# Attention in steps of two units on TensorE, with four exponential buffers

### What does this kernel compute?

```python
qkv = jnp.einsum('bsi,oi->bso', x, W_qkv)
Q, K, V = jnp.split(qkv, 3, axis=-1)
Q, K, V = (to_heads(Q), to_heads(K), to_heads(V))
Q, K = (apply_rope(Q), apply_rope(K))
scores = jnp.einsum('bhqd,bhkd->bhqk', Q, K) / jnp.sqrt(jnp.float32(d_k))
scores = jnp.where(causal, scores, -jnp.inf)
attn = jax.nn.softmax(scores, axis=-1)
out = jnp.einsum('bhqk,bhkd->bhqd', attn, V)
```

### What was edited?

TensorE now issues the scores of two units, then the value and sum products of the two units before them, and this order runs on over the ends of iterations: the scores of an iteration's first two units come ahead of the last two value and sum products of the iteration before. The exponential buffers are four instead of three. The score buffers stay two.

```diff
-            exp_b = [sbp(f"exp_b{i}", [128, 1024], BF16) for i in range(3)]
+            exp_b = [sbp(f"exp_b{i}", [128, 1024], BF16) for i in range(4)]
...
                 for it, (sl, j) in enumerate(ITERS):
-                    for n in range(NU[sl]):
+                    for n in range(0, NU[sl], 2):
                         scores(it, n)
-                        if n >= 2:
-                            av(it, n - 2)
-                    av(it, NU[sl] - 2)
-                    av(it, NU[sl] - 1)
+                        scores(it, n + 1)
+                        if it or n:
+                            pit, pn = (it, n - 2) if n else (it - 1, NU[ITERS[it - 1][0]] - 2)
+                            av(pit, pn)
+                            av(pit, pn + 1)
+                av(len(ITERS) - 1, NU[-1] - 2)
+                av(len(ITERS) - 1, NU[-1] - 1)
...
                         sc.wait_ge(s_sc, u + 1)
-                        if u >= 3:
-                            sc.wait_ge(s_av, u - 2)
-                        sc.activation(exp_b[u % 3][:].rearrange("p (e c) -> p e c", e=2)[:, :, 0:w],
+                        if u >= 4:
+                            sc.wait_ge(s_av, u - 3)
+                        sc.activation(exp_b[u % 4][:].rearrange("p (e c) -> p e c", e=2)[:, :, 0:w],
```

More of the change, by code:

```diff
@@ L432, in av @@
                                       v_run[bi][:, t * 128 + hh * 64:t * 128 + (hh + 1) * 64],
-                                      exp_b[u % 3][:, hh * 512 + off:hh * 512 + off + nc_],
+                                      exp_b[u % 4][:, hh * 512 + off:hh * 512 + off + nc_],
                                       tile_position=(0, hh * 64), **place)
@@ L492, in dve_attn @@
                             if d < 4:
-                                edge = exp_b[u % 3][:].rearrange("p (e c) -> p e c", e=2)[:, :, 0:128]
+                                edge = exp_b[u % 4][:].rearrange("p (e c) -> p e c", e=2)[:, :, 0:128]
                                 v.tensor_tensor(edge, edge, mask_e[:, :, d % 2, :],
@@ L497, in dve_attn @@
                                 w = WIDTH[sl][n]
-                                edge = exp_b[u % 3][:].rearrange("p (e c) -> p e c", e=2)[
+                                edge = exp_b[u % 4][:].rearrange("p (e c) -> p e c", e=2)[
                                     :, :, 0:w].rearrange("p e (r c) -> p e r c", r=2)[:, :, :, 0:128]
```

### What does the profiler show before the change?

One profiled execution on the slowest core, in us unless ns is written; L12 is line 12 of the kernel. 1 busy time (PEld: TensorE's weight loads), 2 busy tenths in 40 slices (PEclk: granted clock), 3 DMA queues, 4 the chain that ended last, 5 costly groups with the idle time before them and its releaser, 6 DMA issues.

```text
span 1131.4 us, 17808 instructions; the slowest of 8 cores (1120.8 to 1131.4 us)
## 1 busy us (share of the span) xinstructions
PE 950.6 (84%) x5800; PEld 351.3 (31%) x5800; DVE 285.1 (25%) x651; ACT 728.4 (64%) x915; POOL 49.0 (4%) x62
## 2 busy tenths in 40 slices
PE   5699999999847787788888888889988887688884
PEld 2244444444312222222222222222222223233331
DVE  1112432224612211111110110000000002466663
ACT  1133333332246688889899988999999994355554
POOL 2010022230000000000000000000000000000000
PEclk9899999999966699999999999999999998799997
DMA  9789666668552422333233224223223002033331
GB/s 138 142 145 197 161 159 158 164 162 177 140 110 71 105 84 85 84 89 95 61 97 86 61 80 121 56 65 77 80 80 79 1 1 75 22 106 96 112 112 75
DMA packets 51324, 113.53 MB, mean 100 GB/s; under 512 B 7075, under 2 KB 34979, under 8 KB 47268
## 3 DMA queue, kind: packets, MB, share of 16 engines
q1 hardware_dynamic: 44036, 88.11, 27.1%
q0 software_dynamic: 7200, 24.28, 13.6%
HBM read 107.29 MB, written 29.36 MB: 121 GB/s over the span
## 4 chain that ended last, share of the span: by engine, by line
PE 65%; ACT 13%; issue 10%; DVE 6%; DMA 4%; DVEq 0%; ACTq 0%; POOL 0%; SPq 0%; POOLq 0%
PE pSC L411 16%; PE pAV L431 15%; PE pKQ L236 13%; PE pC L251 10%; PE pSM L436 9%; ACT exp_b L467 9%; DMA w_v<-wvT 3%; ACT sq L619 2%; PE pF L592 1%; DVE exp_b L500 1%; DVE y L682 1%; DVE uf L705 1%; DVE uf L708 1%; ACT recb L456 1%; PE pO L569 1%
## 5 line engine op out<-in xcount | busy, mean ns | idle before, releaser
L467 ACT ACTIVATE exp_b<-pSC 128x1024 bf16<-128x1024 f32 (+1 forms) x576 | 514.4, 1012 | 69.8 <-PE pSC L411 69.1
L411 PE MATMUL pSC<-q_run,k_run 64*128 64x512 bf16 (+3 forms) x1280 | 221.7, 363 | 76.3 <-ACT exp_b L467 63.4
L431 PE MATMUL pAV<-exp_b,v_run 128*64 128x512 bf16 (+3 forms) x1280 | 240.0, 378 | 32.6 <-DVE exp_b L500 29.8
L436 PE MATMUL pSM<-exp_b,ones_v 128*64 128x512 bf16 (+3 forms) x1280 | 228.4, 360 | 0.0
L411 PEld LDWEIGHTS pSC<-q_run,k_run 64*128 64x128 bf16 x1280 | 66.2, 94 | 306.1 <-issue 303.5
L273 ACT CAST kraw<-pKQ 128x1024 bf16<-128x1024 f32 x48 | 48.6, 1012 | 127.7 <-PE pKQ L236 113.9
L431 PEld LDWEIGHTS pAV<-exp_b,v_run 128*64 128x64 bf16 x1280 | 75.2, 108 | 164.8 <-issue 159.3
L236 PE MATMUL pKQ<-x_T,w_k 128*128 128x512 bf16 x512 | 118.0, 385 | 9.5 <-DMA x_T<-x_kvT 9.5
L251 PE MATMUL pC<-w_v,x_T 128*128 128x512 bf16 x512 | 118.2, 385 | 8.7 <-DMA w_v<-wvT 8.7
L494 DVE TENSOR_TENSOR exp_b<-exp_b,maskb 128x256 bf16<-128x256 bf16 x128 | 37.4, 292 | 326.5 <-ACT exp_b L467 326.5
L592 PE MATMUL pF<-w_fT,xqT 128*128 128x512 bf16 x256 | 62.8, 402 | 37.5 <-DVE xqT L720 37.5
(11 more groups left out here) (69 smaller groups left out, 435.6 us busy)
## 6 DMA issues: line engine op xcount, KB each, us to landing
x_T<-x_kvT POOLq DMA_DIRECT2D x8, 1024.0 KB, 10.9
k_scr<-krot SPq DMA_DIRECT2D x32, 256.0 KB, 5.3
v_scr<-v_stg SPq DMA_DIRECT2D x8, 1024.0 KB, 6.2
k_run<-k_scr SPq DMA_DIRECT2D x32, 256.0 KB, 4.7
v_run<-v_scr SPq DMA_DIRECT2D x8, 1024.0 KB, 7.2
xo<-x_own SPq DMA_DIRECT2D x16, 512.0 KB, 5.4
out<-yout SPq DMA_DIRECT2D x16, 512.0 KB, 3.6
k_run<-k_scr SPq DMA_DIRECT2D x32, 192.0 KB, 4.1
```

Of the source, the lines that this page charges most:

```text
L411: m = te.matmul(pSC[u % 2][:, e * 512 + off:e * 512 + off + nc_], k_run[bi][r, t * 128:(t + 1) * 128], q_run[bi][r, c0:512], start=True, s ...
L431: te.matmul(pAV[it % 2][hh * 64:(hh + 1) * 64, c0:512], v_run[bi][:, t * 128 + hh * 64:t * 128 + (hh + 1) * 64], exp_b[u % 3][:, hh * 512 ...
L436: m = te.matmul(pSM[it % 2][hh * 64:(hh + 1) * 64, c0:512], ones_v[:], exp_b[u % 3][:, hh * 512 + off:hh * 512 + off + nc_], tile_position ...
L467: sc.activation(exp_b[u % 3][:].rearrange("p (e c) -> p e c", e=2)[:, :, 0:w], pSC[u % 2][:].rearrange("p (e c) -> p e c", e=2)[:, :, 0:w] ...
```

### What were the times without the change?

| What | Value |
|---|---|
| median of 3 runs | 1133.04 us |
| the profiled execution | 1132.9 us |
| its span on the slowest core (core 3) | 1131.4 us |
| TensorE busy | 950.6 us (84%) |
| ScalarE busy | 728.4 us (64%) |
| ScalarE busy from 740 to 940 us | 187.31 of 200 us |
| ScalarE busy from 340 to 420 us | 56.51 of 80 us |
| granted TensorE clock from 340 to 420 us | 0.75 of full speed |
| granted TensorE clock from 420 to 940 us | 0.99 to 1.00 |

### What happened to the run time?

New time over old: 0.9852, so faster.

The kernel took 1116.92 us (median of 4 runs) against 1133.84 us before: a ratio of 0.9852 with a 95% interval of 0.9824 to 0.9881, 1.5% faster. The profiled execution took 1115.8 us, with a span of 1114.3 us on its slowest core (core 1; before it was core 3). One of the four executions on either side, and one of four in some experiments, fell into a slower state with a lower clock on the cores of one die, so every ratio, and every time from here on, is that of the other executions: 1133.0 us before and 1115.8 us after.

What follows compares the result with a forecast made beforehand. The prediction took ScalarE's exponentials to bound attention. From 1133 us it subtracted 55 us for iteration ends and added 29 us for the loop in pairs, giving 1107 us, with 1083 to 1134 us in 8 cases of 10.

Steps and rivals of the forecast that it cites:

- ScalarE bounds attention: From about 340 to 940 us, ScalarE's exponentials set the pace of attention, one every 0.914 us.
- The ends of iterations give back 55 us: At iteration ends, ScalarE waits for scores behind masked last products; 55 us of its 69.1 us idle counted as gone.
- Pairs add a loop of 1.99 us: Inside every pair, from exponential through scores and products to exponential: 3.91 us per four units, 0.98 each against 0.914.
- The term that was mis-sized: Cost of the longer loop in pairs: 0.065 us for each of 448 full-width units, 29 us added.
- Fewer changes of tile shape help TensorE: On TensorE, two changes of tile shape per pair instead of four leave it room; no time was assigned.
- The fourth buffer keeps ScalarE from waiting for value products: A fourth exponential buffer spares ScalarE waits for value products but removes nothing of the loop; no time was assigned.
- The way to the other side: Loop costs 0.12 us a unit through masks and half-speed clock, ends return only 35 us: 1152 us; no separate chance given.

### Why was the prediction right in kind and 10 us too hopeful?

The change does two things. It groups TensorE's work in pairs, the scores of two units and then the value and sum products of two, where a unit is one block of 128 keys against 512 queries; and it runs this order on over the ends of the 32 iterations. The main cause, outright: it joins a gain of about 53 us at the ends and a loss of about 35 us from the pairs. With the order running over the ends of iterations and nothing else changed, the kernel took 1080.9 us instead of 1133.6. With the pairs put on top of that, which is the whole change, it took 1115.8 us. With the pairs and without the order over the ends it took 1176.0 us. The forecast was 1107 us in a range of 1083 to 1134 us.

**ScalarE bounds attention.** This was right. Ten exponentials in a row took 9.24 us before, one every 0.914 us, and in the kernel with the order over the ends alone 22 in a row, the last one narrower, took 20.03 us, the same pace. The Trainium skill, "ScalarE: Activation LUTs", section "What ACT_TABLE_LOAD costs", says that ACTIVATE instructions in a row overlap by about 93 ns; the trace is near it with 0.11 us, from 1.02 us for one and 0.914 us from one start to the next.

**The ends of iterations give back 55 us.** Nearly right: they gave 53 us by themselves. ScalarE's idle time behind score products fell from 69.1 to 11.9 us when only the order over the ends changed. Before, ScalarE waited 1.57 us at the end of a long iteration, because the scores of the next iteration stood behind the last two masked value and sum products. Now they stand ahead of them, and the waits at the end of such an iteration come to 0.5 to 0.7 us. The forecast gave no working for its 55 of 69.1 us and did not separate the clock, so some of the closeness is luck. The forecast also put 22.5 us of waiting into the eight short iterations of 6 units, but it read a stretch without the first of them; all eight had 24.9 us. Of the 53 us, 20 came in these eight and only 10 to 11 in each eight of the longer ones. In the window from 345 to 420 us the slowest core's granted TensorE clock was 0.75 before and 1.00 with the ends run over alone; before, TensorE stood idle there once for about 1.2 us and once for 0.9 us at most ends of an iteration, and with the ends run over for at most 0.8 us. The extra 10 us of the short iterations, an estimate from these differences, went with the clock; no run changes the clock alone.

**Pairs add a loop of 1.99 us.** The mechanism was right. It goes from the end of an odd exponential through the next odd scores, four value and sum products and the next even scores to an exponential. The trace has 2.01 us for it, and four exponentials take 3.94 us (forecast 3.91) instead of 3.66, in every kernel with this order and at least four exponential buffers. Three runs tie the loss to the order. With six exponential buffers and the sum products moved behind the next even scores, the same work took 1073.6 us and ScalarE's idle time behind scores was 5.8 us. With six exponential buffers and the order left alone, the ratio to the kernel before was 0.9873 against 0.9852 with four. With pairs alone the kernel was 42 us slower than before.

**The term that was mis-sized.** The forecast had 29 us for the loop, all of it in the 448 full-width units, and nothing for the last four units of each iteration, which are narrower or hold two key blocks. The pairs cost 35 us. Added up over the starts of all exponentials (mean of the eight cores), they lengthened the full-width units by 25 us and the last four by 9 us. The first figure is below the forecast although each loop was slightly longer, because the gap of 0.17 us stands before 85 full-width exponentials on the slowest core and not before every fourth of the 448. The second was missing: before the last exponential but one of most iterations ScalarE now waits 0.50 us, and in the short iterations 0.57 or up to 1.6 us, where the order over the ends alone has about 0.16 us. ScalarE's own times on the slowest cores show the loss again: against the kernel with the ends alone, its idle time behind scores is 30.5 us longer (42.4 - 11.9) and its busy time 7.0 us longer (521.9 - 514.9). The busy time grows because after each gap an exponential no longer overlaps the one before it. With 2 us less from the ends and 6 us more for the pairs, 1107 becomes 1115 us.

**Fewer changes of tile shape help TensorE.** True and worth nothing here. Inside a group of value and sum products the next one starts after 0.21 to 0.24 us; across a change of tile shape it takes 0.32 us. The Trainium skill, "TensorEngine Tiling (Array Packing)", section "Key Properties", says that switching the tiling mode drains TensorE, and these steps agree with it. The pairs halve the number of changes, about 0.1 us each. But TensorE was waiting for exponentials, and the kernel with twice as many changes per pair and a shorter loop was 42 us faster.

**The fourth buffer keeps ScalarE from waiting for value products.** Right: with three buffers in the paired order the kernel took 1158.9 us, ScalarE's gaps ended with a sum product instead of scores, and two exponentials took 2.21 us instead of 1.97.

**The way to the other side.** A loss of 54 us in the loop and only 35 us from the ends did not happen. With the pairs alone, where iterations kept their closed ends, the loss was 42 us instead of 35, and the full-width units cost 33 us instead of 25, part of it in stretches at the half-speed clock behind the stalls. With the order over the ends the stalls and most of these stretches were gone.

### What carries over to other kernels?

When two engines pass work back and forth through two buffers, don't only sum the work per unit: follow the loop from the release of a buffer through everything that the releasing engine has queued in front of the next use of it, and divide by the units that it spans. Grouping instructions makes this queue longer, so the engine that bounds the stage can start to wait although the other has time to spare. Running a software pipeline on over the ends of its loops is a change of its own, and should be timed alone.

### What did the runs show that was not expected?

- The two parts are not independent. The ends alone give -53 us and the pairs alone +42 us, a sum of -11 us, but together they gave -17 us. In the kernel with closed ends and pairs, matmuls that take 0.38 us took 0.64 to 0.67 us some 3 us after the stall at the iteration's end, in a stretch of 3.3 us with a granted clock of 0.53; the granted clock from 345 to 420 us was 0.75 there, 0.93 in the whole change, and 1.00 in the kernel with the ends alone.
- A gap of 0.17 us on ScalarE costs 0.28 us, since the overlap of about 0.11 us between two exponentials is lost too. A row of waits therefore understates such a loss: it shows as busy time.
- With the sum products moved, the kernel was faster than with the ends alone, by ratios of 0.9455 and 0.9539 to the kernel before, about 9 us. ScalarE idles 5.8 instead of 11.9 us behind scores. The starts of the exponentials put 5 us of the gain in the last four units of an iteration and 4 us in the full-width ones.
